# Output projections in the score banks, and the gate products behind the second attended half

### Which function is being tuned?

```python
x = x + jnp.tanh(g_xattn[0]) * xattn(_layernorm(x), ctx_1024, ...)
x = x + jnp.tanh(g_ffn[0]) * ffn(_layernorm(x), ...)

# xattn
q = (tgt @ Wq_w.T + Wq_b).reshape(b, sq, 16, 32)
scores = jnp.einsum('bthd,bshd->bhts', q, k * scale) + attn_bias + pad
ctx = jnp.einsum('bhts,bshd->bthd', softmax(scores), v)
out = ctx.reshape(b, sq, 512) @ out_w.T + out_b

# ffn
logits = x @ gate_w.T + gate_b
idx = jnp.argmax(softmax(logits), axis=-1)
pos = cumsum(one_hot(idx))[idx] - 1          # place in the expert's buffer, kept if < 640
hdn = relu(jnp.einsum('ecd,edf->ecf', buf, w1) + b1)
eout = jnp.einsum('ecf,efd->ecd', hdn, w2) + b2
out = eout[idx, pos] * top_prob
```

### Which lines change?

The output projections of the bodies that are not at the tail leave the `acc` ring: they write the two banks of `sc[1]`, as the last group already did. Six uses of the ring per body remain of eight. The gate logits move on TensorE from before `attend(1)` to behind it, and on VectorE `gate()` moves behind `ctx_lower(1)`. TensorE waits for the evicted scores before it projects, and before the next body's scores of `sc[1]` for the residual that reads the projection. Only group 14, in body 15, still projects into the ring.

```diff
-ACC_USES = [("AV", -1, 0), ("Q", 1, 0), ("Q", 1, 1), ("GATE", -2, 0), ("AV", -1, 1), ("O", -1, 0), ("O", -1, 1),
-            ("CUM", -2, 0)]
+ACC_USES = [("AV", -1, 0), ("Q", 1, 0), ("Q", 1, 1), ("AV", -1, 1), ("GATE", -2, 0), ("CUM", -2, 0)]
@@ use_before
-            shift = next(x[1] for x in TP_USES + ACC_USES if x[0] == st)
+            shift = -1 if st == "O" else next(x[1] for x in TP_USES + ACC_USES if x[0] == st)
@@
+def in_ring(I):
+
+    return is_fixed(I) and num(I) == TAIL
@@
+        projected_full = sem("projected_full")
@@
         def projected(I, t):
 
-            if in_tail(I, -1):
-                return sc[1][:, t, :]
-            return acc[ring_use("acc", I, "O", t)[0]][:, :]
+            if in_ring(I):
+                return acc[ring_use("acc", I, "O", t)[0]][:, :]
+            return sc[1][:, t, :]
@@ VectorE, residual
-                    else:
+                    elif in_ring(I):
                         bank, n = ring_use("acc", I, "O", t)
                         dve.wait_ge(acc_full[bank], n + 1)
+                    else:
+                        dve.wait_ge(projected_full, g1 * 2 + (t + 1))
@@ VectorE, body
                 q_lower(1)
+                ctx_lower(1)
                 gate()
-                ctx_lower(1)
                 sums(1)
@@ TensorE, scores
+                    if t == 0 and q == 1:
+                        wait(pe, x1_ready, (num(I, -1)) * 2)
@@ TensorE, project
-                    else:
+                    elif in_ring(I):
                         freed("acc", I, "O", t)
                         full = acc_full[ring_use("acc", I, "O", t)[0]]
+                    else:
+                        pe.wait_ge(scores_ready, g * 4 + 4)
+                        full = projected_full
@@ TensorE, body
                 queries(1)
+                attend(1)
                 gate_logits()
-                attend(1)
                 project(0)
                 project(1)
                 count_tokens()
```

### What does the profiler show before the change?

How to read it: one execution, slowest core, us unless ns; L and a number is a source line. 1 busy time by engine, 2 the same in 40 slices (tenths; PEclk the granted TensorE clock), 3 DMA queues, 4 the chain that set the end, 5 groups by cost and what they waited for, 6 DMA issues and landing times.

```text
span 1140.4 us, 20421 instructions
## 1 busy us (share of the span) xinstructions
PE 1097.7 (96%) x6908; PEld 999.2 (88%) x6908; DVE 689.9 (61%) x1182; ACT 515.7 (45%) x788; POOL 318.1 (28%) x395
## 2 busy tenths in 40 slices
PE   6899999999999999899999999999999999999996
PEld 6689999999999998798889989988999999988895
DVE  4477878887877886644466633366634453346673
ACT  5555555566656555422335523235333323333551
POOL 5345666666666666510001000010000010001000
PEclk9899999999999999979999999999999999999999
DMA  9841222222222211135227452236442233225640
GB/s 334 301 148 56 86 73 84 74 75 85 77 74 75 79 65 64 45 108 198 76 97 253 155 178 75 75 100 228 148 151 75 75 130 117 75 76 192 210 137 17
DMA packets 66364, 135.18 MB, mean 119 GB/s; under 512 B 4059, under 2 KB 4201, under 8 KB 66213
## 3 DMA queue, kind: packets, MB, share of 16 engines
q1 hardware_dynamic: 61317, 120.31, 30.9%
q0 software_dynamic: 4720, 12.83, 3.0%
q10 hardware_dynamic: 176, 0.07, 0.0%
HBM read 101.42 MB, written 34.49 MB: 119 GB/s over the span
## 4 chain that ended last, share of the span: by engine, by line
PE 82%; issue 5%; DVE 5%; ACT 3%; POOL 2%; DMA 1%; ACTq 0%; SPq 0%; POOLq 0%; DVEq 0%
PE sc L1851 13%; PE sc L1853 12%; PE sc L1852 12%; PE acc L1851 10%; PE acc L1853 10%; PE acc L1852 10%; PE tp L1877 3%; PE sc L1916 1%; PE tp L1851 1%; PE tp L1852 1%; PE tp L1853 1%; PE sc L1858 1%; PE tp L1962 1%; PE tp L2164 1%; PE tp L1928 1%
## 5 line engine op out<-in xcount | busy, mean ns | idle before, releaser
L1171 ACT ACTIVATE hid<-sc,b1T 128x320 f32<-128x320 f32 (+2 forms) x169 | 88.3, 524 | 311.6 <-PE sc L1853 245.5
L879 POOL DMA_INDIRECT out_dram<-xr x27 | 27.0, 998 | 608.6 <-DVE xr L1751 602.8
L1688 DVE CAST hidT1h<-hid 128x256 fp32r<-128x256 f32 (+2 forms) x64 | 24.7, 385 | 140.0 <-ACT hid L1171 133.8
L722 POOL TENSOR_TENSOR s<-s,rden 128x1232 f32<-128x1232 f32 x32 | 72.0, 2252 | 53.9 <-DVE rden L1433 53.8
L967 ACT ACTIVATE PTh<-tp 128x512 fp32r<-128x512 f32 x80 | 47.2, 593 | 81.5 <-PE tp L1877 81.3
L713 POOL TENSOR_TENSOR s<-s,mx 128x1232 f32<-128x1232 f32 x32 | 72.3, 2263 | 41.8 <-DVE mx L1384 41.7
L1851 PE MATMUL acc<-xnTl,WqTh 128*128 128x256 f32 x256 | 74.8, 292 | 0.4 <-DVE xnTl L1441 0.4
L1852 PE MATMUL acc<-xnTh,WqTl 128*128 128x256 f32 x256 | 72.4, 283 | 0.0
L1853 PE MATMUL acc<-xnTh,WqTh 128*128 128x256 f32 x256 | 72.3, 282 | 0.0
L1377 DVE TENSOR_TENSOR PTl<-tp,PTh 128x512 fp32r<-128x512 f32 x80 | 54.4, 689 | 27.9 <-ACT PTh L967 26.5
L1688 DVE CAST hidT0h<-hid 128x256 fp32r<-128x256 f32 (+2 forms) x64 | 24.7, 387 | 73.2 <-ACT hid L1171 73.2
(11 more groups left out here) (297 smaller groups left out, 3634.0 us busy)
## 6 DMA issues: line engine op xcount, KB each, us to landing
raw_w<-in_L_ffn_w_dram SPq DMA_DIRECT2D x64, 1024.0 KB, 6.9
dispatched_rows<-row SPq DMA_DIRECT2D x1, 10320.0 KB, 33.9
xr<-dispatched_rows SPq DMA_DIRECT2D x7, 1290.0 KB, 7.9
x_in<-in_x_dram SPq DMA_DIRECT2D x17, 512.0 KB, 4.9
out_dram<-row SPq DMA_DIRECT2D x16, 512.0 KB, 2.8
row<-in_x_dram SPq DMA_DIRECT2D x15, 512.0 KB, 3.7
raw_w<-in_L_xattn_Wkv_w_dram SPq DMA_DIRECT2D x2, 1024.0 KB, 9.0
b2b<-in_L_ffn_b_dram SPq DMA_DIRECT2D x8, 256.0 KB, 4.5
```

The lines of the kernel that those rows point to most:

```text
L722: pool.tensor_tensor(st, st, rden[p][:, t, :].unsqueeze(2).to_broadcast([P, HEADS, KEYS]), ALU.mult).then_inc(p_ready, 1)
L879: pool.indirect_dma_start(out_flat, bass.IndirectOffsetOnAxis(ap=xr[odd][:, b, C_TOK:C_TOK + 1].bitcast(I32), axis=0), xr[odd][:, b, 0:D], ...
L1171: act.activation(dst, up_out(j, k, h, alone), ACT.Relu, bias=b1T[:, bass.ds(col + j, 1)]).then_inc(hid_made, 2 // parts_of(k))
L1688: dve.tensor_copy(hi, hid_of(j, k)).then_inc(hid_hi, 1)
```

### What were the times without the change?

| | us |
|---|---|
| median of 3 runs | 1135.56 |
| lowest, highest | 1134.93, 1140.08 |
| profiled execution, its own time | 1142.1 |
| profiled execution, span | 1140.4 |
| TensorE busy (96% of the span) | 1097.7 |
| VectorE busy (61%) | 689.9 |
| ScalarE busy (45%) | 515.7 |
| GpSimd busy (28%) | 318.1 |
| mean granted TensorE clock | 0.981 |

### What did the forecast say?

TensorE was taken to bound the first phase, streaming nearly without a gap. Two waits removed gave 1135.6 - 6.4 = 1129.2 us; a little taken off the gain for a possible division wait made 1130.0, range 1126.5 to 1136.

### Did it help?

The edit saved 1.1% of the run time.

The changed kernel takes 1126.52 us (median of 4 executions, 1123.61 to 1128.85) against 1137.82 us for the kernel before in the same comparison (1134.93 to 1140.11). The ratio is 0.9889, with a 95% interval of 0.9867 to 0.9911: faster by 1.1%, or some 12.6 us (10 to 15); the two medians are 11.3 us apart. The forecast was 1130.0 us with a range from 1126.5, a gain of 5.6 us. The direction was right; the gain is more than double.

What follows compares the result with a forecast made beforehand.

Steps and rivals of the forecast that it cites:

- two short waits: TensorE, first phase: waits at the second attended half and the projection's third chunk both go, 0.46 us a body, 6.4 over 14.
- The wait of the second attended half for the queries' bank: TensorE after the gate logits: 0.23 us for the second queries' lower part in nearly every body, gone with the first queries' bank.
- The wait inside the output projection for the second half's lower part: TensorE, projection's third chunk: starts at 354.81 instead of 354.58, a step of 0.23 us, which goes.
- The gate logits cover the eviction of the second half: TensorE behind the second half: 1.85 us of gate logits cover an eviction of about 1.8 us, so the projection runs through.
- The new place of the gate steps might delay the softmax division and give part back: Next body's transposes: gate steps end at 354.5 to 355.1, leaving 0 to 0.2 us of wait for GpSimd's second division.
- The strongest case for slower: Gate steps 2.2 us later push sums and division back up to 0.9; bodies 0.5 us longer, about 1142; slower's chance 0.11.

### Why the prediction found the direction and missed the size

The main cause is the one that the forecast named: TensorE lost two short waits in every body of the first phase. What failed is their price. The forecast put the two at 0.23 us each, 0.46 us a body, read from the idle time and from one step of the rows. A body that ran wholly at 2.4 GHz went from 27.06 to 26.30 us, 0.76 us; over the 13 bodies in which the wait stood (the forecast counted 14) that is 9.9 us of the 12.6 measured (interval 10 to 15).

**The wait of the second attended half for the queries' bank: right, its price too low.** The forecast took the 0.23 us of idle time written beside the row. The true price is the difference from start to start: the gate logits before it held TensorE for 2.00 to 2.08 us before and 1.70 after. The idle time in a row begins where the last product is modelled to end, which is here 0.15 us after the moment at which the next could have started. With that wait alone removed, by giving the second half a free bank, the stretch of gate logits and half fell by 0.36 us, and from the gate logits to the half it was 1.70 us at once; so the wait cost 0.36 us and not 0.23. In a kernel with the new order but the projections still in the ring, a wait whose row shows 0.15 us cost 0.30. In the changed kernel the stretch fell by 0.44 us, but 0.08 of it only moved: the first product behind the gate products is slower to let the next one start, and that is now the projection's (0.32 us in place of 0.23) and no longer the half's (0.20 to 0.22 in place of 0.12). The Trainium skill says in "TensorE: Matmul & The Clock Gate", section "Step-by-step: what each phase is for", that in a stream the drain of one matmul overlaps the filling of the next. The rows agree: 16 products with a written duration of 1.85 us occupy 1.70 us in a stream.

**The wait inside the output projection for the second half's lower part: right, its price too low.** The projection runs through four chunks, and the third could not start before that lower part was written. 0.23 us was taken for this, from a step of 0.46 us between two starts where 0.23 is usual. The product behind it was also slower to let the next one start (0.33 to 0.34 against 0.23), so the wait cost about 0.33 us. The whole projection fell from 5.85 to 5.58 us, 0.27, as its first product became slower. The stretch and the projection together give 0.71 of the 0.76 us; the last 0.05 is spread over the rest of the body and was not traced.

**The gate logits cover the eviction of the second half: right, with the help of two chunks.** They start at 345.19 and the projection at 346.89; the lower part is begun at 346.26, took 0.88 us, and is there when the third chunk wants it at 348.36. Where the projection used the half's own bank, and so needed the whole lower part at its start, the gate logits were not enough and 0.30 us was lost.

**The new place of the gate steps might delay the softmax division and give part back: wrong.** The forecast took off 0.8 us of the total for it; no such loss shows. The next body's transposes started at 352.83 and the division ended at 350.23 + 2.25 = 352.48: a slack of 0.35 us, against 0.29 before. The strongest case for slower, a body longer by 0.5 us, did not come about either. Counted from the body's start the gate steps did begin 2.0 us later (20.68 against 18.64 us), and ended at 22.0 us, where the forecast had 22.3 to 22.9. But the lower part of the second half began 2.3 us earlier, and the sums and the division 0.9 us earlier, about as much as the body got shorter. The gate steps also became cheaper by moving, from 2.8 to 1.3 us for the six together. Groups of VectorE's instructions between 90 and 430 us, busy time and mean ns; the first two are before, the last two after:

```profile
L1416 DVE SCALAR_TENSOR_TENSOR wr<-lm,rank 128x16 f32<-128x16 f32 x12 | 12.4, 1034 | 0.4
L1423 DVE TENSOR_TENSOR oh<-wr,wm 128x16 f32<-128x16 f32 x12 | 7.5, 622 | 1.3 <-DVE wm L1419 1.0
```

```profile
L1421 DVE SCALAR_TENSOR_TENSOR wr<-lm,rank 128x16 f32<-128x16 f32 x13 | 2.3, 175 | 0.5
L1428 DVE TENSOR_TENSOR oh<-wr,wm 128x16 f32<-128x16 f32 x13 | 2.3, 175 | 1.2 <-DVE wm L1424 0.9
```

The same 128x16 operations took 1034 and 622 ns on average before and 175 ns after; `lm`, the one ahead of them, still took 398 ns after (634 before). Before, they ran while GpSimd added the bias to the residual rows; now that pass is nearly over when they start. In the body looked at it ran from 345.34 to 347.85 us, and the gate steps began at 347.17. That this pass is what slowed them is read from the times; no run moved it by itself.

**What each part of the change is worth.** With the score banks alone the ratio was 1.0011 (0.9991 to 1.0031): nothing. With the order alone, projections still in the ring, it was 0.9945 (0.9921 to 0.9969), and a body 26.69 us: half of the body's gain (0.37 of 0.76 us), as the first projection then waits for the reader of the second half's bank. With the order of before and only the second half's bank freed it was 0.9947 (0.9923 to 0.9970) and a body 26.83 us: the freed wait gave 0.36 us, but the projection, held up by slow gate steps on VectorE, took 6.01 us in place of 5.85. With the changed kernel's VectorE order put back the ratio was 0.9989 (0.9971 to 1.0007): the gain was lost, since VectorE stood 2.19 us before the late gate logits and the projection waited 0.68 us for the lower part in the body looked at (0.22 to 1.16 in all of them).

**What is not settled.** The bodies leave 2.7 us of the 12.6; their 9.9 us lie at the lower end of the interval, and the medians are 11.3 us apart. In the profiles the tail of the first phase is 3.3 us shorter, with 10.2 us instead of 17.1 at the lower clock. Three profiles with the new order in all bodies showed the short course and three with the old order the long one; changing the order of the last body alone gave 64.8 us and 64.2 us, both with the short 10.2 us at the lower clock, in runs with a stop of their own. In bodies 2 to 14 the lower clock cost 3.7 us in the profile before and 2.0 in the one after; in the kernel with only the second half's bank freed it did not appear there at all, and what picks the bodies was not found. Whether the change sets the clock's course in the tail, or the timing of the phase as a whole does, is open. One profile stands behind each of these figures.

### What carries over to other kernels?

Price a wait of TensorE from start to start against the same products in an unbroken stream, and not by the idle time beside the row: here 0.15 us of idle was 0.30 us of time, 0.23 was 0.38, and 0.51 was 0.67. In a ring of two banks the product two places ahead decides what is waited for, so put a short independent product between the writer of a result and its user, and keep every bank's last reader older than the work in between. Move the reader on the evicting engine as well: with VectorE's order put back, the whole gain was lost (ratio 0.9989).

### What did the runs show of the hardware?

A small VectorE operation with both inputs in SBUF took some seven times as long beside GpSimd's work. Operations on 128x16 took 1.27 and 1.21 us in a body of a kernel with the old order, where they fall beside GpSimd's row additions (372.19 to 374.73 us; the two operations ran from 372.25 to 374.77), and 0.17 to 0.18 us where they don't. The Trainium skill, "SBUF — State Buffer", section "SBUF: two separate sides", says that VectorE and GpSimd share a port pair that one of them holds for its whole instruction, and that for a VectorE operation with two SBUF inputs this holds only against a GpSimd operation that reads SBUF. The rows fit: of the six gate steps only the three with two SBUF inputs (`lm`, `wr`, `oh`) stretched, to means of 634, 1034 and 622 ns in the kernel before; `lg`, which reads PSUM, and the two reductions stayed at 170 to 175 ns.

In the changed kernel with the old order in its last body before the tail, a stop of TensorE of 1.84 us, with busy stretches on both sides, was followed by a granted clock of 0.50 at 420 to 422 us (1.2 instead of 2.4 GHz), and the gate logits and the second half took 5.56 us, where the same order takes 3.94 at the full clock and without a wait. Such a stop did not always have this sequel: in the kernel before TensorE waited 1.94 us until 457.26 us, and its granted clock stayed at 1.00 until 483 us. And the clock fell without one: in the same profile it was 0.50 at 324 to 326 us, with no wait of TensorE in that body longer than 0.23 us.
